# A Mamba and mixture-of-experts layer: experts computed on sorted token tiles, scan states turned on TensorE

## Chip, cores and metric

One Trainium2 chip, one of its cores. The metric is the device time of one execution in microseconds. A core has five engines with queues of their own: TensorE (PE in the profile, its weight loads PEld), VectorE (DVE), ScalarE (ACT), GpSimd (POOL) and SyncE (SP), which issues the transfers of the kernel before. They meet only through semaphores.

## The reference, cut

`x` has 4 x 1024 tokens of 256 numbers. `xn` is its layer norm. The output is `x` + a Mamba block of `xn` + a mixture of experts of `xn`:

```python
# Mamba: 512 inner channels, 16 states each, a sequence of 1024 steps
x_in, z = split(xn @ in_proj_w.T)
x_in = silu(conv(x_in) + conv_b)                     # 4 taps
dbc = x_in @ x_proj_w.T                              # delta_in, Bp, Cp
delta = softplus(delta_in @ dt_proj_w.T + dt_proj_b)
h = exp(delta * A) * h + delta * Bp * x_in           # scan over the tokens, for each state
y = sum_over_states(h * Cp) + D * x_in
mamba = (y * silu(z)) @ out_proj_w.T
# experts: 32, of which the router takes 8 a token
top_v, top_i = top_k(sigmoid(xn @ Wr + br), 8)
w = top_v / sum(top_v), zero for the other experts
down_e = (silu(xn @ Wg[e] + bg[e]) * (xn @ Wu[e] + bu[e])) @ Wd[e] + bd[e]
moe = shared_expert(xn) + sum_over_e(w[:, e] * down_e)
```

## The kernel before

The 4096 tokens are cut into 8 chunks of 512 (`CHUNKS`), two to a sequence. A chunk runs in 16 steps; step s handles state s of all 512 channels (four blocks of 128, `G`) and, beside it, two of the 32 experts (`EN`) for all 512 tokens. Every expert sees every token; the router's weights, zero for the experts not chosen, come in on TensorE as rows spread over the partitions (`p_w`, L1337).

Channels lie in the partitions. For one state VectorE multiplies `du2` (delta times x) with the row of B that TensorE has spread in `p_bc` (`inputs`, L1137), scans four blocks (`scan`, L1118), and multiplies the states with the row of C (L1160); GpSimd adds the product to `y` (`add_y`, L561). ScalarE makes the decay of each block in the one bank `p_decay` (`decay`, L758), which the scan must have read before the next is written. For an expert TensorE makes gate and up (`gate`, `up`, L1193), each factor split in a high and a low float32r part so that a product is three passes; ScalarE, GpSimd and VectorE make the hidden tile (L766 to L781, L567, L1124, L1131), GpSimd its low part (L573), TensorE the down product (`down`, L1345).

Order is written out by hand: every engine runs the same loop over chunks and steps, with places (`PLACES`) in a step where side work is slipped in. `FILLS` says which. Side work is of three kinds: of the chunk before (`post`: output projection, store), of this chunk (`own`: gate z, shared expert) and of the next (`pre`: norm, router L1269, input projection, convolution L945, B and C L1277, delta L1284 with its softplus, L1063, and its product with x, L1072). So the router and the norm of a chunk lie under the steps of the chunk before, and only chunk 0's stand ahead of the first step. All DMAs are issued by SyncE. The weights, split in parts, are stored once and then read again for each chunk (`load_gu`, `load_dn`).

```python
inputs(0); scan(0); inputs(1); scan(1); times_up(0); beside(table, ch, s, "start")
scan(2); times_weight(0); scan(3); beside(table, ch, s, "early")
hc = h * C; times_up(1); times_weight(1); beside(table, ch, s, "late")   # VectorE, one step, shortened
```

## Time and profile before

| | us |
|---|---|
| median of 3 runs (2159.05 to 2165.87) | 2161.28 |
| span of the profiled execution | 2155.8 |
| TensorE busy in it | 1892.4 |
| VectorE busy in it | 1925.6 |
| ScalarE busy in it | 1225.5 |
| GpSimd busy in it | 1484.3 |

The span runs from the first to the last instruction of one profiled execution; the runs' time has some 5.5 us more around it. Busy time is the union of an engine's instructions. DMA-issuing instructions are not in it, and a matmul's end is modelled, so that two that follow each other overlap in the records: the distance from start to start says more than a duration. A float32 matmul is two records.

### The profile page before, as it was taken

How to read it: one execution, taken by the hardware profiler on the slowest of the kernel's cores; microseconds unless marked ns; L12 is line 12 of the kernel's file. 1: busy time of each engine (PE TensorE's matmuls, PEld its weight loads, DVE VectorE, ACT ScalarE, POOL GpSimd, SP SyncE). 2: the span in 40 equal slices, each digit the busy share in tenths (PEclk: the TensorE clock that was granted, in tenths of full speed). 3: DMA queues.
4: the chain of work that ended last, by engine and by line, in shares of the span. 5: the costliest groups of instructions: out<-in, count | busy, mean ns of one | idle time of the engine just before them, and what ended most of it. 6: DMA issues, size and time to landing. Idle time of an engine off the chain costs nothing.

```text
span 2155.8 us, 25252 instructions
## 1 busy us (share of the span) xinstructions
PE 1892.4 (88%) x6625; PEld 1236.8 (57%) x6625; DVE 1925.6 (89%) x2003; ACT 1225.5 (57%) x2138; POOL 1484.3 (69%) x911
## 2 busy tenths in 40 slices
PE   6688897989979899798988989899897989979987
PEld 3356554666546655565655665556555666646654
DVE  3599999999899998899989999899989999899995
ACT  2566566555655556456555555556566555655663
POOL 0498798666766668666686667766677666876774
PEclk9898999989989899899998999999998989989998
DMA  9333333223223222223232223223222223223331
GB/s 292 120 153 140 141 157 140 101 107 121 97 98 125 99 103 110 100 99 117 104 121 100 99 99 122 93 101 125 102 107 103 99 99 129 91 101 119 128 124 54
DMA packets 65768, 250.03 MB, mean 116 GB/s; under 512 B 8666, under 2 KB 21946, under 8 KB 48842
## 3 DMA queue, kind: packets, MB, share of 16 engines
q1 hardware_dynamic: 65610, 248.25, 31.5%
q8 instruction: 60, 0.98, 0.2%
q14 instruction: 98, 0.80, 0.1%
HBM read 216.76 MB, written 44.04 MB: 121 GB/s over the span
## 4 chain that ended last, share of the span: by engine, by line
PE 35%; DVE 30%; issue 17%; POOL 8%; ACT 6%; DVEq 1%; POOLq 0%; ACTq 0%
DVE h L1118 9%; PE p_up L1193 8%; PE p_out L1345 7%; PE p_gate L1193 7%; DVE h L1137 6%; DVE act_tile L1124 4%; DVE hc L1160 4%; PE p_side L1193 4%; POOL act_tile L567 3%; PE p_side L1284 3%; DVE scratch L945 3%; ACT p_decay L758 2%; POOL y L561 2%; PE p_side L1225 2%; POOL hid_lo L573 2%
## 5 line engine op out<-in xcount | busy, mean ns | idle before, releaser
L1118 DVE TENSOR_TENSOR_SCAN h<-p_decay,h_last,h 128x512 f32<-128x512 f32 x512 | 655.1, 1280 | 55.2 <-ACT p_decay L758 38.9
L561 POOL TENSOR_TENSOR y<-y,hc 128x1024 f32<-128x1024 f32 x256 | 616.4, 2408 | 112.1 <-DVE hc L1160 78.0
L758 ACT ACTIVATE p_decay<-delta,a_neg 128x512 f32<-128x512 f32 x512 | 352.0, 687 | 431.5 <-DVE h L1118 426.5
L567 POOL TENSOR_TENSOR act_tile<-act_tile,gate_in 128x512 f32<-128x512 f32 x256 | 338.7, 1323 | 351.5 <-ACT act_tile L773 351.5
L1193 PE MATMUL p_up<-xnT,w_gu 128*128 128x512 f32 x1536 | 467.8, 444 | 61.1 <-DVE act_tile L1124 60.7
L1193 PE MATMUL p_gate<-xnT,w_gu 128*128 128x512 f32 x1536 | 431.3, 418 | 12.1 <-ACT gate_in L768 11.2
L1193 PEld LDWEIGHTS p_up<-xnT,w_gu 128*128 128x128 f32 x1536 | 300.2, 207 | 193.5 <-DVE act_tile L1124 109.8
L573 POOL TENSOR_TENSOR hid_lo<-act_tile,hid_hi 128x512 fp32r<-128x512 f32 x256 | 353.0, 1379 | 77.1 <-ACT hid_hi L781 77.0
L1345 PE MATMUL p_out<-hid_hi,w_dn 128*128 128x512 f32 x1024 | 381.1, 414 | 0.2 <-POOL hid_lo L573 0.2
L1193 PEld LDWEIGHTS p_gate<-xnT,w_gu 128*128 128x128 f32 x1536 | 289.4, 196 | 119.1 <-issue 31.3
L1137 DVE TENSOR_TENSOR h<-du,p_bc 128x1024 f32<-128x1024 f32 x256 | 307.6, 1202 | 9.3 <-issue 5.7
L1160 DVE TENSOR_TENSOR hc<-h,p_bc 128x2048 f32<-128x2048 f32 x128 | 292.2, 2283 | 8.3
L1345 PEld LDWEIGHTS p_out<-hid_hi,w_dn 128*128 128x128 f32 x1024 | 207.2, 202 | 57.5 <-issue 6.6
L766 ACT ACTIVATE act_tile<-p_gate,half_gate_b 128x512 f32<-128x512 f32 x256 | 173.2, 676 | 99.2 <-PE p_gate L1193 50.7
L1345 PE MATMUL p_out<-hid_lo,w_dn 128*128 128x512 f32 x512 | 210.3, 411 | 0.0
L1124 DVE SCALAR_TENSOR_TENSOR act_tile<-p_up,up_b,act_tile 128x512 f32<-128x512 f32 x256 | 188.0, 734 | 6.3 <-POOL act_tile L567 6.3
L781 ACT ACTIVATE hid_hi<-act_tile 128x512 fp32r<-128x512 f32 x256 | 159.2, 622 | 58.0 <-DVE act_tile L1131 56.7
L1131 DVE SCALAR_TENSOR_TENSOR act_tile<-act_tile,p_w 128x512 f32<-128x512 f32 x256 | 172.7, 675 | 17.5 <-PE p_w L1337 3.9
L768 ACT ACTIVATE gate_in<-p_gate,gate_b 128x512 f32<-128x512 f32 x256 | 173.7, 678 | 0.0
L773 ACT ACTIVATE act_tile<-act_tile 128x512 f32<-128x512 f32 x256 | 159.2, 622 | 0.0
L1337 PE MATMUL p_w<-rows,pick 8*128 8x512 f32 x256 | 128.5, 502 | 16.4 <-DVE act_tile L1131 15.9
L945 DVE SCALAR_TENSOR_TENSOR scratch<-x_pad,conv_w,scratch 128x512 f32<-128x512 f32 x96 | 112.6, 1173 | 33.8 <-ACT scratch L651 16.6
(128 smaller groups left out, 1854.8 us busy)
## 6 DMA issues: line engine op xcount, KB each, us to landing
w_gu<-gu_store SPq DMA_DIRECT2D x112, 1024.0 KB, 5.4
w_dn<-dn_store SPq DMA_DIRECT2D x112, 512.0 KB, 3.3
gu_store<-w_gu SPq DMA_DIRECT2D x16, 1024.0 KB, 3.9
gu_store<-in_w_gu SPq DMA_DIRECT2D x4, 2048.0 KB, 21.7
w_gu<-gu_store SPq DMA_DIRECT2D x16, 512.0 KB, 4.0
dn_store<-w_dn SPq DMA_DIRECT2D x16, 512.0 KB, 4.7
x_ln<-in_x SPq DMA_DIRECT2D x9, 512.0 KB, 4.7
dn_store<-in_w_dn SPq DMA_DIRECT2D x4, 1024.0 KB, 24.7
```

The lines of the kernel that those rows point to most:

```text
L561: pool.tensor_tensor(y[:, blocks, :], y[:, blocks, :], hc[:, blocks, :], ALU.add)\
L567: pool.tensor_tensor(act_tile[j][:, :], act_tile[j][:, :], gate_in[j][:, :], ALU.mult)\
L573: pool.tensor_tensor(hid_lo[j][:, :], act_tile[j][:, :], hid_hi[j][:, :].bitcast(F32), ALU.subtract).then_inc(s_hid_lo, 1)
L758: act.activation(p_decay[:, :], delta[ch.half][:, g, :], ACT.Exp, scale=a_neg[:, s * G + g:s * G + g + 1]).then_inc(s_decay, 1)
L768: act.activation(gate_in[j][:, :], p_gate[:, :], ACT.Identity, bias=gate_b[:, s * EN + j:s * EN + j + 1]).then_inc(s_gate_in, 1)
L945: dve.scalar_tensor_tensor(out=conv[g % 2], in0=tile[:, tap:tap + T], scalar=conv_w[:, g, tap:tap + 1], in1=conv[g % 2], op0=ALU.mult, op1 ...
L1118: dve.tensor_tensor_scan(h[:, g, :], p_decay[:, :], u_in[:, g, :], h_last[:, s, g:g + 1], ALU.mult, ALU.add).then_inc(s_scan, 1)
L1124: dve.scalar_tensor_tensor(out=act_tile[j][:, :], in0=p_up[:, :], scalar=up_b[:, s * EN + j:s * EN + j + 1], in1=act_tile[j][:, :], op0=AL ...
L1137: dve.tensor_tensor(u_in[:, blocks, :], du2[:, blocks, :], all_blocks(p_bc, 2), ALU.mult)\
L1160: dve.tensor_tensor(hc[:, :, :], h[:, :, :], all_blocks(p_bc), ALU.mult).then_inc(s_hc, 1)
L1193: mm = pe.matmul(out[:, :], w, x, start=(start and at == 0), stop=(stop and at == len(passes) - 1))
L1345: mm = pe.matmul(p_out[m][:, :], w_dn[k][:, part, j, m * P:(m + 1) * P], hid[:, :], start=False, stop=(last and part == 1))
```

## The change

All eight chunks are normed and routed first, in rounds, before any step. `route` counts for each expert the tokens that chose it, rounds up to tiles of 128 and gives each token-expert pair a slot. In steps 0 to 35 GpSimd scatters the normed rows (with router weights and token number, 290 numbers) to their slots in HBM, 8 indirect DMAs a step: 256 of 128 rows and 32 that fill the spare slots. There are always 288 tiles. In steps 38 to 121 they are computed two at a time (a pair: `gate_up`, `down`), in plain float32: SyncE loads rows, weights of the tile's expert, the weight column and the token numbers; TensorE turns the rows; the down product comes out with tokens in the partitions, ScalarE scales it, and GpSimd adds it by an indirect DMA to the output (the first tile of a pair) or to `odd_sum` (the second). The output begins as a copy of x; at the end one DMA adds `odd_sum` to it. An add waits for the last one on its target.

The scan still has channels in the partitions, but its result is turned: TensorE transposes the four blocks of a state to tokens in the partitions (`turn_h`, 16 transposes a step), and VectorE multiplies them with C, now a number per partition, and adds them to `y` in one operation (`add_y`). In chunks 0 and 1 the scan's input is made on ScalarE in the turned layout and turned back on TensorE (`make_uT`, `turn_u`); from chunk 2 on GpSimd makes it (`make_u`) from a row of B that a DMA has spread over the partitions. Two banks hold decay or input. The input, shared and output projections are plain float32 in place of three float32r passes. The products of the shared expert's down matrix and of the biases are folded in the output projection. `SIDE` takes the place of `FILLS`, with places 1 to 3 in a step; the loops are unrolled.

The core of the diff (routing, projections and softplus are left out, as are most removed lines):

```diff
+TILES = 288
+PAIRS = TILES // 2
+TURNED = 2
+SPREAD_PER_STEP = 8
+FIRST_MOE = 38
+W_RING = 6
+X_RING = 4
+COL_RING = 8
+LAST_MOE = 122
+U_SLOTS = 6
+U_HALVES = 3
...
+def pairs_in(n):
+    span = LAST_MOE - FIRST_MOE
+    at = min(max(n - FIRST_MOE, 0), span)
+    upto = min(max(n + 1 - FIRST_MOE, 0), span)
+    return list(range(at * PAIRS // span, upto * PAIRS // span))
...
+            def load_pair(q):
...
+                if q >= X_RING:
+                    sp.wait_ge(S["x_turned"], q - X_RING + 1)
+                slots = slot_store[2 * q * P:(2 * q + 2) * P, :].rearrange("(t p) r -> p t r", p=P)
+                sp.dma_start(xt[q % X_RING], slots[:, :, 0:DM]).then_inc(S_xt[q % X_RING], 16)
+                k = q % COL_RING
+                for j in range(2):
+                    tile = 2 * q + j
+                    expert = sp.value_load(tile_expert[0:1, tile:tile + 1], min_val=0, max_val=NE - 1)
+                    w = tile % W_RING
+                    if tile >= W_RING:
+                        sp.wait_ge(S["down"], (tile - W_RING) // 2 + 1)
+                    sp.dma_start(w_tile[w], io["expert_w"][bass.ds(expert, 1), :, :].rearrange("o p c -> p (o c)"))\
+                      .then_inc(S_w[w], 16)
+                    if j == 0 and q >= COL_RING:
+                        sp.wait_ge(S["y_rows"], 2 * (q - COL_RING) + 2)
+                    sp.dma_start(w_col[:, k, j:j + 1], slot_store[tile * P:(tile + 1) * P, bass.ds(expert + W0, 1)],
+                                 allow_slow_non_contiguous=True).then_inc(S_col[k], 16)
+                if q >= COL_RING:
+                    for j in range(2):
+                        sp.wait_ge(S_added[j], 16 * (adds_before[2 * (q - COL_RING) + j] + 1))
+                sp.dma_start(token_of[:, k, :], slots[:, :, ID_COL], allow_slow_non_contiguous=True)\
+                  .then_inc(S_no[k], 16)
...
+                pool.indirect_dma_start(
+                    slot_store[:, :], bass.IndirectOffsetOnAxis(ap=slot_of[:, at:at + 1], axis=0),
+                    rows[j % 2][:, t, :], None).then_inc(S_spread[j % 2], 16)
...
+            def spread_some(n):
+                for at in range(SPREAD_PER_STEP * n, SPREAD_PER_STEP * (n + 1)):
+                    if at < NE:
+                        spread_spare(at)
+                    elif at < NE + CHUNKS * TT * TOPK:
+                        spread(at - NE)
...
+            def add_tile(tile):
+                q, j = divmod(tile, 2)
+                k = q % COL_RING
+                pool.wait_ge(S["y_rows"], tile + 1)
...
+                wait(pool, S_added[j], 16 * adds_before[tile])
+                if j == 0:
+                    pool.wait_ge(S_no[k], 16 * (q // COL_RING + 1))
+                pool.indirect_dma_start(
+                    (io["out"], odd_sum)[j][:, :],
+                    bass.IndirectOffsetOnAxis(ap=token_of[:, k, j:j + 1].bitcast(U32), axis=0),
+                    y_rows[q % 2][:, j, :], None, compute_op=ALU.add).then_inc(S_added[j], 16)
...
+            def make_u(n, half):
+                c, k = n // NS, n % 3
+                m = 2 * n + half
+                if n == TURNED_STEPS:
+                    pool.wait_ge(S["u"], G * TURNED_STEPS)
+                if half == 0:
+                    pool.wait_ge(S_b[k], 16 * b_loads(n))
+                pool.wait_ge(S["du"], 2 * c + half + 1)
+                back = m - U_HALVES
+                if back // 2 >= TURNED_STEPS:
+                    pool.wait_ge(S["scan"], G * (back // 2) + 2 * (back % 2) + 2)
+                blocks = slice(2 * half, 2 * half + 2)
+                area_at = (m % U_HALVES) * 2
+                pool.tensor_tensor(u_area[:, area_at:area_at + 2, :], du[:, blocks, :],
+                                   b_all[k].rearrange("p (o t) -> p o t", o=1).broadcast_to([P, 2, T]),
+                                   ALU.mult).then_inc(S["uP"], 1)
...
+            for n in range(ALL_STEPS):
+                c, s = divmod(n, NS)
+                if n >= 1 and (n - 1) // NS % 2 == 0:
+                    keep_h(n - 1)
+                if n + 1 < ALL_STEPS and not turned((n + 1) // NS):
+                    make_u(n + 1, 0)
+                spread_some(n)
+                q = down_pair(n - 1, 1)
+                if q is not None:
+                    add_tile(2 * q)
+                    add_tile(2 * q + 1)
+                beside(table, c, s, 1)
+                if n + 1 < ALL_STEPS and not turned((n + 1) // NS):
+                    make_u(n + 1, 1)
+                q = down_pair(n, 0)
+                if q is not None:
+                    add_tile(2 * q)
+                    add_tile(2 * q + 1)
...
+                act.activation(u_area[:, m % U_SLOTS, :], du[:, t, :], ACT.Copy, scale=bcT[c % 2][:, t, s:s + 1])\
+                   .then_inc(S["uT"], 1)
...
+            def make_decay(n, g):
+                c, s = divmod(n, NS)
+                m = G * n + g
+                if m % (G * NS) == 0:
+                    act.wait_ge(S["delta"], c + 1)
+                wait(act, S["scan"], m - 1)
+                target = decay_sb[:, g % 2, :] if turned(c) else p_u[g % 2][:, :]
+                act.activation(target, delta[c % 2][:, g, :], ACT.Exp, scale=a_neg[:, s * G + g:s * G + g + 1])\
+                   .then_inc(S["decay"], 1)
...
+            def gate(q):
+                act.wait_ge(S["gu"], q + 1)
+                wait(act, S["gated"], q - 1)
+                act.activation(gate_tanh[q % 2], p_gu[:, 0:2 * NI], ACT.Tanh, scale=0.5).then_inc(S["gate_tanh"], 1)
+            def take_xg(q):
+                act.wait_ge(S["x_turned"], q + 1)
+                wait(act, S["gu"], q - 1)
+                act.activation(xgT[q % 2].rearrange("p k t -> p (k t)"), p_x[:, :], ACT.Copy).then_inc(S["xgT"], 1)
+            def take_down(q):
+                act.wait_ge(S["down"], q + 1)
+                act.wait_ge(S_col[q % COL_RING], 32 * (q // COL_RING + 1))
+                for j in range(2):
+                    if q >= 2:
+                        act.wait_ge(S_added[j], 16 * (adds_before[2 * q - 4 + j] + 1))
+                    act.activation(y_rows[q % 2][:, j, :], p_dn[:, j * DM:(j + 1) * DM], ACT.Copy,
+                                   scale=w_col[:, q % COL_RING, j:j + 1]).then_inc(S["y_rows"], 1)
...
+            def scan(n, g):
+                c, s = divmod(n, NS)
+                dve.wait_ge(S["decay"], G * n + g + 1)
+                if turned(c):
+                    dve.wait_ge(S["u"], G * n + g + 1)
+                    decay, u = decay_sb[:, g % 2, :], p_u[g % 2][:, :]
+                else:
+                    m = 2 * n + g // 2
+                    if g % 2 == 0:
+                        dve.wait_ge(S["uP"], 2 * (n - TURNED_STEPS) + g // 2 + 1)
+                    decay, u = p_u[g % 2][:, :], u_area[:, (m % U_HALVES) * 2 + g % 2, :]
...
+                dve.tensor_tensor_scan(h[n % 2][:, g, :], decay, u, initial, ALU.mult, ALU.add).then_inc(S["scan"], 1)
+            def add_y(n, t):
+                c, s = divmod(n, NS)
+                dve.wait_ge(S["hT"], TT * n + t + 1)
+                if s == 0:
+                    dve.wait_ge(S["got"], turn[f"Dx{t}", c] + 1)
+                    if t == 0:
+                        dve.wait_ge(S["got"], turn["bcT", c] + 1)
+                else:
+                    dve.wait_ge(S["y"], TT * (n - 1) + t + 1)
+                tile = y[c % 2][:, t, :]
+                dve.scalar_tensor_tensor(out=tile, in0=p_h[t % 2][:, :], scalar=bcT[c % 2][:, t, NS + s:NS + s + 1],
+                                         in1=tile, op0=ALU.mult, op1=ALU.add).then_inc(S["y"], 1)
+            def gated_up(q):
+                dve.wait_ge(S["gate_tanh"], q + 1)
+                wait(dve, S["hid"], q)
+                dve.scalar_tensor_tensor(out=gated, in0=gate_tanh[q % 2], scalar=1.0, in1=p_gu[:, 0:2 * NI],
+                                         op0=ALU.add, op1=ALU.mult).then_inc(S["gated"], 1)
+                dve.wait_ge(S["gated"], q + 1)
+                wait(dve, S["down"], q - 1)
+                dve.tensor_tensor(hid[q % 2], gated, p_gu[:, 2 * NI:4 * NI], ALU.mult).then_inc(S["hid"], 1)
...
+            for n in range(ALL_STEPS):
+                c, s = divmod(n, NS)
+                scan(n, 0)
+                if n >= 1:
+                    add_y(n - 1, 0)
+                scan(n, 1)
+                if n >= 1:
+                    add_y(n - 1, 1)
+                if gu_pair(n - 1, 1) is not None:
+                    gated_up(gu_pair(n - 1, 1))
+                beside(table, c, s, 1)
+                scan(n, 2)
+                if n >= 1:
+                    add_y(n - 1, 2)
+                if gu_pair(n, 0) is not None:
+                    gated_up(gu_pair(n, 0))
+                beside(table, c, s, 2)
+                scan(n, 3)
+                if n >= 1:
+                    add_y(n - 1, 3)
...
+            def turn_h(n, t):
+                pe.wait_ge(S["scan"], G * (n + 1))
+                wait(pe, S["y"], TT * n + t - 1)
+                for g in range(G):
+                    mm = pe.transpose(p_h[t % 2][:, g * P:(g + 1) * P], h[n % 2][:, g, t * P:(t + 1) * P], ident[:, :])
+                mm.then_inc(S["hT"], 1)
+            def turn_u(n, g):
+                m = G * n + g
+                pe.wait_ge(S["uT"], TT * (n + 1))
+                wait(pe, S["scan"], m - 1)
+                for t in range(TT):
+                    slot = (TT * n + t) % U_SLOTS
+                    mm = pe.transpose(p_u[g % 2][:, t * P:(t + 1) * P], u_area[:, slot, g * P:(g + 1) * P], ident[:, :])
+                mm.then_inc(S["u"], 1)
...
+                for i in range(2):
+                    for k in range(KM):
+                        at = (2 * i + k) * NI
+                        mm = pe.matmul(p_gu[:, i * 2 * NI + j * P:i * 2 * NI + (j + 1) * P], w[:, at:at + NI],
+                                       xgT[q % 2][:, k, j * P:(j + 1) * P], start=False,
+                                       stop=(j == 1 and i == 1 and k == 1), skip_group_check=True)
...
+            def down(q):
+                pe.wait_ge(S["hid"], q + 1)
+                wait(pe, S["y_rows"], 2 * q)
+                for j in range(2):
+                    mm = pe.matmul(p_dn[:, j * DM:(j + 1) * DM], hid[q % 2][:, j * P:(j + 1) * P],
+                                   w_tile[(2 * q + j) % W_RING][:, GU_COLS:W_COLS], start=True, stop=True)
+                mm.then_inc(S["down"], 1)
...
+                if n >= 1:
+                    turn_h(n - 1, 0)
+                    turn_h(n - 1, 1)
+                if turned(c):
+                    turn_u(n, 2)
+                beside(table, c, s, 1)
+                if first is not None:
+                    gate_up(first, 0)
+                if n >= 1:
+                    turn_h(n - 1, 2)
+                if first is not None:
+                    gate_up(first, 1)
+                if turned(c):
+                    turn_u(n, 3)
+                if n >= 1:
+                    turn_h(n - 1, 3)
+                if first is not None and first + 1 < PAIRS:
+                    turn_tokens(first + 1)
+                if down_pair(n, 0) is not None:
+                    down(down_pair(n, 0))
+                beside(table, c, s, 2)
+                if turns and not new_chunk:
+                    turn_u(n + 1, 0)
+                if second is not None:
+                    gate_up(second, 0)
+                beside(table, c, s, 3)
+                if turns and not new_chunk:
+                    turn_u(n + 1, 1)
+                if second is not None:
+                    gate_up(second, 1)
+                    if second + 1 < PAIRS:
+                        turn_tokens(second + 1)
+                    if down_pair(n, 1) is not None:
+                        down(down_pair(n, 1))
+                if gu_pair(n + 1, 0) == 0:
+                    turn_tokens(0)
+                for place_no in range(4, 7):
+                    beside(table, c, s, place_no)
+                if turns and new_chunk:
+                    turn_u(n + 1, 0)
+                    turn_u(n + 1, 1)
```

## Rows read from the trace of the kernel before

**Rows 1.** The page, part 1: busy us, share of span and instructions.
```profile
PE 1892.4 (88%) x6625; PEld 1236.8 (57%) x6625; DVE 1925.6 (89%) x2003; ACT 1225.5 (57%) x2138; POOL 1484.3 (69%) x911
```

**Rows 2.** By stretch: length, busy per engine (count), PE clock, DMA share, GB/s.
```profile
730.00:990.00 260.00, 232.87 (x828) 153.38 (x827) 239.60 (x249) 150.06 (x264) 179.10 (x110) 0.94 0.29 106
350.00:360.00 10.00, 5.71 (x13) 3.60 (x13) 9.84 (x7) 5.22 (x10) 8.28 (x5) 0.71 0.37 154
0.00:70.00 70.00, 44.23 (x125) 23.17 (x126) 27.28 (x67) 15.92 (x32) 7.99 (x14) 0.90 0.87 269
```

**Rows 3.** Groups by form: out<-in xcount | busy us, mean ns | idle before.
```profile
L1118 DVE TENSOR_TENSOR_SCAN h<-p_decay,h_last,h 128x512 f32<-128x512 f32 x512 | 655.1, 1280 | 55.2 <-ACT p_decay L758 38.9
L1137 DVE TENSOR_TENSOR h<-du,p_bc 128x1024 f32<-128x1024 f32 x256 | 307.6, 1202 | 9.3 <-issue 5.7 <-PE p_bc L1353 2.9 <-DVE h_last L1106 0.7
L1160 DVE TENSOR_TENSOR hc<-h,p_bc 128x2048 f32<-128x2048 f32 x128 | 292.2, 2283 | 8.3
L1124 DVE SCALAR_TENSOR_TENSOR act_tile<-p_up,up_b,act_tile 128x512 f32<-128x512 f32 x256 | 188.0, 734 | 6.3 <-POOL act_tile L567 6.3
L925 DVE SCALAR_TENSOR_TENSOR z_gate<-z_tanh,p_side 128x512 f32<-128x512 f32 x32 | 21.8, 682 | 19.8 <-ACT z_tanh L671 19.8
L561 POOL TENSOR_TENSOR y<-y,hc 128x1024 f32<-128x1024 f32 x256 | 616.4, 2408 | 112.1 <-DVE hc L1160 78.0 <-ACT y L624 33.9
L510 POOL TENSOR_TENSOR rstd<-var_eps,minus_half 128x4 f32<-128x4 f32 x8 | 8.3, 1034 | 0.7
```

**Rows 4.** Groups by form: side work on VectorE.
```profile
L945 DVE SCALAR_TENSOR_TENSOR scratch<-x_pad,conv_w,scratch 128x512 f32<-128x512 f32 x96 | 112.6, 1173 | 33.8 <-ACT scratch L651 16.6 <-ACT x_pad L645 15.0
...
L945 DVE SCALAR_TENSOR_TENSOR scratch<-x_pad,conv_w,scratch x96: 750/754/2321, 34.2 to 1787.3; 128x512 f32<-128x512 f32 x96
...
L1063 DVE TENSOR_TENSOR delta<-delta,scratch 128x2048 f32<-128x2048 f32 x8 | 26.3, 3294 | 2.4 <-ACT scratch L712 2.4
L1072 DVE TENSOR_TENSOR du<-delta,xs 128x2048 f32<-128x2048 f32 x8 | 24.7, 3087 | 0.9
```

**Rows 5.** Timeline of TensorE: start us, length us, engine, line, operation, xcount.
```profile
67.93 3.70 PE L1284 MATMUL p_side<-xs,dt_fused 128*128 128x512 f32 x8 [1.35 <-ACT delta L697]
...
957.98 1.08 PE L1269 MATMUL p_side<-router_w,xnT 128*128 128x32 f32 x8
...
959.32 1.08 PE L1269 MATMUL p_side<-router_w,xnT 128*128 128x32 f32 x8
...
977.11 0.60 PE L1244 MATMUL p_side<-ident,o_area 128*128 128x128 f32 x4
977.63 0.50 PE L1337 MATMUL p_w<-rows,pick 8*128 8x512 f32 x1
...
1057.09 1.67 PE L1193 MATMUL p_gate<-xnT,w_gu 128*128 128x512 f32 x6
1058.59 0.40 PE L1345 MATMUL p_out<-hid_hi,w_dn 128*128 128x512 f32 x1
```

**Rows 6.** The longest wait (us in total, times, longest), and the page's chain.
```profile
ACT p_decay L758 <- DVE h L1118: 426.5, 292, 6.8
...
PE 35%; DVE 30%; issue 17%; POOL 8%; ACT 6%; DVEq 1%; POOLq 0%; ACTq 0%
```

**Rows 7.** Timeline: an issue on SyncE's queue (127 more for this tile).
```profile
1003.84 0.33 SPq L335 DMA_DIRECT2D w_dn<-dn_store  x1
```

**Rows 8.** DMA issues: xcount, KB each, median us from issue to landing.
```profile
w_dn<-dn_store SPq DMA_DIRECT2D x112, 512.0 KB, 3.3
...
dn_store<-in_w_dn SPq DMA_DIRECT2D x4, 1024.0 KB, 24.7
```

**Rows 9.** Groups by form: norm and routing, the first and last of fifteen.
```profile
L874 DVE BATCH_NORM_STATS2 stats<-x_ln 128x6 f32<-128x256 f32 x32 | 11.2, 412 | 5.5 <-SPq L327 5.5
...
L1001 DVE TENSOR_TENSOR aff_top<-aff_top,aff_inv 128x128 f32<-128x128 f32 x8 | 10.2, 1269 | 0.0
```

2099 lines of the change are left out of this document (1063 added, 1036 removed), and 13 rows, old and new, of tables (FILLS, SIDE).

## The prediction

> **What bounds the kernel now.** I read four views in this order: the busy shares, the busy times by stretch, the groups of instructions, the waits. Over the whole span TensorE and VectorE are both near nine tenths busy [rows 1], so no idle engine is waiting to be filled. By stretch it is sharper: in the 260 us of a typical chunk (730 to 990) VectorE is busy 239.6 us, TensorE 232.9, GpSimd 179.1, ScalarE 150.1 [rows 2]. A chunk has 16 steps, so a step takes 16.25 us of which VectorE works 15.0. The ratio, 16.25 / 15.0 = 1.08, is what the coupling of two nearly full engines costs; I use it again. The groups [rows 3] say what VectorE's 15 us are: four scans at 1.28 us, two input products at 1.20, one product with C at 2.28, four expert products near 0.7. ScalarE's longest wait is for the scan to give back its one decay bank [rows 6]; it isn't the bound. The chain of waits agrees: TensorE 35%, VectorE 30%, "issue" 17% [rows 6]. So a change pays only as far as it takes work from TensorE and VectorE together.
>
> **What the change does to TensorE.** The reader needs four spacings from the timeline [rows 5]. A float32 product of 512 columns appears as two records; eight records take 3.70 us, so one product takes 0.87 us net of the drain. A float32 product with 128x128 weights and few columns is set by the loading: the router's five per token tile repeat after 1.34 us, 0.27 us each. A transpose takes (977.63 - 977.11) / 4 = 0.13 us. Six float32r products take 1.50 us to the next instruction, 0.25 each.
> Before, every expert sees every token: 32 experts x 32 token tiles = 1024 tiles. After, 288 tiles are computed whatever the router chooses, 3.6 times fewer. A pair of tiles costs two bias products (0.26), eight float32 products of 128 columns (8 x 0.27 = 2.16), four transposes (0.53) and two down products of 256 columns (2 x 0.47): 3.9 us. 144 pairs lie in 84 steps (38 to 121), 1.71 a step, two in five steps of seven. Turning the states costs 16 transposes a step, 2.1 us; in the first 32 steps the scan input is turned too, 2.1 more. A chunk's other work is 40 products of 512 columns (35 us), 24 of 256 (11), 28 transposes (4) and 16 small products (4): 54 us, 3.4 a step. A step with pairs averages 2.1 + 6.7 + 3.4 = 12.2 us.
>
> **What it does to VectorE.** Gone: input products, C products, expert products on whole chunks. There stay four scans, 5.12 us; four additions of a turned state (PSUM and SBUF operand, a per-partition scalar, as the 0.734 us group [rows 3]), 2.94. Each pair of tiles adds two operations of 256 columns: the 0.68 us group less 256 columns at the 1.06 ns a column that lies between the products of 1024 and 2048, all [rows 3], 0.42 each, 0.85 together. Side work: twelve convolution taps at 0.75 to 1.17, eight gates at 0.68, the sums and products of 2048 at 3.1 to 3.3 [rows 4], together about 26 us a chunk, 1.6 a step. That is 8.06 + 1.6 = 9.65 us without pairs, 11.1 with.
>
> **GpSimd and the DMA.** From chunk 2 on, GpSimd multiplies two halves of 1024 a step, 2 x 2.41 = 4.8 us [rows 3]; about 1.1 us of side work and 0.1 of keeping states come to it. New are 288 scattering DMAs, eight a step in steps 0 to 35, and 288 adding ones, 3.4 a step. No DMA of before is issued by GpSimd, so their price on the engine, c, is bounded: from below by an issue on SyncE's queue, 0.33 us [rows 7]; from above by 2.4 us, the longest regular GpSimd operation [rows 3]. I take 1.2, near the 1.03 us of a GpSimd instruction on four elements [rows 3], which its data can't account for. The first 32 steps then cost GpSimd 8 x 1.2 + 1.1 = 10.7 us, about VectorE's 9.65 x 1.08 = 10.4; steps with pairs cost it 6.0 + 3.43 x 1.2 = 10.1, beside 14 elsewhere. The adds wait for their predecessor on the same target. Behind a waiting add stand make_u of the next step and the side work, and VectorE's scan waits for make_u. Its landing time is bounded by 3.3 us for 512 KB and 24.7 us for a DRAM copy [rows 8]; a target is touched about every 7 us, so up to some 7 us it is hidden.
> The Trainium skill (DMA: Bandwidth & Descriptors, Anatomy of one DMA — SWDGE (gpsimd) path) gives a GpSimd DMA about 2.0 us plus its bytes over 436 GB/s, most of it the write receipt and generation only "small, variable". No trace here shows it; by that estimate c would be small and the sum some 20 us lower.
> SyncE gets six DMAs and two register loads a pair; at 0.33 us an issue [rows 7] these are hidden. The weights, 768 KB a pair, were before 1.5 MB a step; bytes don't bind (106 GB/s in a chunk [rows 2]).
>
> **The sum.** Steps with pairs: I went through the 16 steps with the placement of the side work and took the larger of the two engines each time. With two pairs TensorE has 9.7 us + side work (up to 8.4, in the step of the output projection), VectorE 9.8 + side work (up to 4.5, the convolution): the maxima sum to 222 us, 13.9 a step. With one pair 177 us, 11.0. Weighted 5 to 2: 13.1; times 1.08: 14.1. 84 x 14.1 = 1184.
> Steps 0 to 31: GpSimd's 10.7 x 32 = 342. Steps 32 to 35 have spreads and products on GpSimd, 9.6 + 4.8 + 0.2 = 14.6 each, and two more at 10.4: 79. Steps 122 to 127, without the next chunk's work: 9.3 x 6 = 56.
> Before the steps, all eight chunks are normed and routed. The fifteen VectorE groups from the statistics to the weighing, the first and last in [rows 9], sum to 81 us for eight chunks; chunk 0's own side work adds 19, the sorting about 27 (a scan of 1024, some six passes of 1024 at 1.2, 32 maxima, some 25 small ones), the first load 6, turning chunk 0's input 6. These were spread under the old steps and now nothing hides them; with some 27 for handoffs 166 us. Before, the stretch up to the first steps was about 70 to 80 us [rows 2].
> The end: four transposes with gating, two output halves and a last adding DMA, 28 us; the 4 MB addition of the odd tiles runs beside the last steps.
> 166 + 342 + 79 + 1184 + 56 + 28 = 1855 us of span. The profiled execution spans 2155.8 us, the median of the runs is 2161.3, 5.5 more; so I say 1860 us.
>
> **Rivals.** (A) The engines couple better than in the old kernel, c is at its lower end: 32 x 9.65 + 6 x 9.65 + 84 x 13.1 + 50 + 22 + 140 for the start = 1680. For it: banks of decay, state and scan input are doubled, where one decay bank made ScalarE wait 426 us [rows 6]. Against: a pair's chain goes through four engines in order.
> (B) **Slower: GpSimd's DMA price.** At c = 2.4 the first 32 steps take 20.3 us (650), the next six 121, steps with pairs 14.2: 166 + 650 + 121 + 1193 + 84 = 2214, with 5.5 some 2220. Place: spread in steps 0 to 35. It decides from c = 2.25, where the sum reaches 2161. For it: GpSimd's operations are slow, 2.41 us where VectorE takes 1.20. Against: a thing that touches 128 indices should not cost what 1024 elements cost.
> The Trainium skill (SBUF — State Buffer, SBUF: two separate sides) warns that a GpSimd DMA of 620 ns took 3100 beside a VectorE copy in two-port mode; by that c = 3.1 everywhere the estimate would be about 2630. Here few VectorE operations are of that kind, and no run shows it.
> (C) **Slower: the chain of adds.** If an add lands only after 10 us, a step with pairs lasts 1.71 x 11.2 = 19.2 and the sum is 2290. It decides from about 9 us. Against: 512 KB landed in 3.3 us [rows 8].
> That the change doesn't do what it says I give no case: the 288 tiles are fixed. TensorE's clock is a small risk: in a stretch with TensorE busy 5.7 of 10 us it was granted 0.71, against 0.94 in a full one [rows 2]; the first 32 steps keep it about 7.6 of 10.4 us.
>
> **Chances.** Forecast (1700 to 2060) 0.62; A 0.16; B 0.10; C 0.08; 0.04 for none of these. Faster 0.83, same 0.02, slower 0.15; 0.3% is about what a measurement of this kernel can tell from no change. The range reaches below A's price for side work that evens out further (TensorE's mean of 12.2 in place of 13.1: 75 us), and up to 2150, just under where B decides: 1650 to 2150.
>
> **What would show it.** By stretch: 150 to 180 us before the first scan, about 10.7 us a step in chunks 0 and 1, 14 with pairs. GpSimd's instructions about 1.2 us apart where eight spreads follow each other; the add's waits short. TensorE's transposes 0.13 us, its expert products 0.27. Wrong if VectorE's scans wait for make_u (then B or C), or if a step with pairs is over 16 us with neither engine full (a chain I haven't seen).

## The result, and the profile after

The changed kernel takes 2208.8 us (median of 4 runs, 2208.0 to 2214.6); the kernel before took 2160.2 us beside it. The ratio is 1.022 with an interval of 1.020 to 1.024: slower, where 1860 us and faster were forecast. The page of the changed kernel, part 1, and the head of its chain of waits; they answer to [rows 1] and the chain in [rows 6]:

```profile
PE 1581.6 (72%) x8172; PEld 1197.9 (54%) x8172; DVE 1360.5 (62%) x1894; ACT 921.2 (42%) x1698; POOL 1369.3 (62%) x982
...
PE 31%; issue 16%; POOL 13%; DVE 12%; DMA 6%; ACT 5%; DVEq 0%; POOLq 0%; ACTq 0%; SPq 0%
```

The work did shrink: VectorE has 565 us less to do than before and TensorE 311 less. But no engine is full any more. By stretch (columns as in [rows 2]): before the first scan, steps 0 to 31, steps 38 to 121 (those with pairs of expert tiles):

```profile
0.00:192.80 192.80, 121.72 (x394) 74.94 (x395) 96.69 (x369) 43.43 (x81) 38.25 (x57) 0.72 0.47 159
...
192.80:568.70 375.90, 249.59 (x1343) 176.04 (x1342) 279.49 (x306) 227.16 (x366) 277.02 (x285) 0.86 0.33 112
658.50:2122.60 1464.10, 1108.84 (x6026) 874.69 (x6025) 883.71 (x1104) 607.99 (x1185) 945.42 (x562) 0.87 0.64 146
```

The third line is the miss. In 1464 us the busiest engine works 1109, and TensorE is granted 0.87 of its clock where a full chunk of before had 0.94. A stage is taken here from the first scan of one step to that of another:

| stage | predicted us | measured us |
|---|---|---|
| before the first scan | 166 | 192.8 |
| steps 0 to 31 | 342 | 375.9 |
| steps 32 to 37 | 79 | 89.8 |
| steps 38 to 121 | 1184 (14.1 each) | 1464.2 (17.4 each) |
| steps 122 to the end | 84 | 84.1 |

280 of the 352 us that the span of 2206.7 lies above the sum are in the steps with pairs. The groups that answer to the prices taken from [rows 3] and bounded by [rows 7, 8]: the addition of a turned state, GpSimd's product, the adding and the scattering DMAs, and their landing.

```profile
L1205 DVE SCALAR_TENSOR_TENSOR y<-p_h,bcT,y 128x512 f32<-128x512 f32 x512 | 375.7, 734 | 291.9 <-PE p_h L1457 291.3
L600 POOL TENSOR_TENSOR u_area<-du,chosen_b 128x1024 f32<-128x1024 f32 x192 | 525.4, 2798 | 39.7 <-DVE du L1156 15.4
L576 POOL DMA_INDIRECT out_y<-y_rows,token_of x144 | 237.2, 1647 | 433.8 <-ACT y_rows L846 396.4
...
L548 POOL DMA_INDIRECT slot_store<-row_ring,slot_of x256 | 252.1, 985 | 74.9 <-issue 74.1
...
L576 POOL DMA_INDIRECT odd_sum<-y_rows,token_of x144 | 226.9, 1576 | 50.2 <-issue 41.3
L1193 DVE TENSOR_TENSOR_SCAN h<-p_u,u_area 128x512 f32<-128x512 f32 x192 | 233.3, 1215 | 31.0 <-POOL u_area L600 31.0
```

```profile
slot_store<-row_ring,slot_of POOLq DMA_INDIRECT x256, 2.5
...
out_y<-y_rows,token_of POOLq DMA_INDIRECT x144, 4.1
```

VectorE's addition has the price assumed. GpSimd's product takes 2.80 us where 2.41 was taken, and an adding DMA 1.58 to 1.65 where 1.2 was. Even so VectorE's scans hardly wait for GpSimd (31 us in this group, none in the one with a starting state). Of the waits in steps 38 to 121 (us in total, times, longest), these bear on the argument:

```profile
POOL out_y L576 <- ACT y_rows L846: 394.6, 98, 13.3
...
DVE area L1211 <- ACT area L833: 280.2, 84, 8.6
PE p_gu L1485 <- DVE area L1215: 263.9, 98, 10.1
...
PEld p_gu L1485 <- ACT area L838: 180.9, 48, 10.5
...
POOL odd_sum L576 <- DMA odd_sum<-y_rows,token_of: 7.7, 8, 1.4
```

TensorE (L1485, the first product of a pair) waits for VectorE (L1215, the hidden values of the pair before), because there is one PSUM bank for gate and up products. VectorE (L1211) waits for ScalarE's tanh of the gates (L833). The weight load of the same product waits for ScalarE too, for its copy of the next pair's turned tokens (L838), which stands right behind the tanh. So the question is why ScalarE is late with the two. A timeline of one such place, in step 4 of chunk 4 (a long step, 28.7 us), in order of time:

```profile
1192.96 1.16 PE L1493 MATMUL p_gu<-area 128*128 128x128 f32 x8
...
1194.39 1.06 PE L1493 MATMUL p_gu<-area 128*128 128x128 f32 x8
...
1197.03 1.88 PE L1360 MATMUL p_side<-xnT,in_w 128*128 128x512 f32 x4
...
1198.94 0.60 ACT L679 ACTIVATE z_tanh<-p_side 128x512 f32<-128x512 f32 x1 [5.73 <-PE p_side L1360]
1199.44 0.69 ACT L827 ACTIVATE p_u<-delta,a_neg 128x512 f32<-128x512 f32 x1
1200.05 0.37 ACT L833 ACTIVATE area<-p_gu 128x256 f32<-128x256 f32 x1
1200.31 0.60 ACT L838 ACTIVATE area<-p_x 128x512 f32<-128x512 f32 x1
...
1200.45 0.42 DVE L1211 SCALAR_TENSOR_TENSOR area<-area,p_gu 128x256 f32<-128x256 f32 x1 [5.11 <-ACT area L833]
1200.91 0.42 DVE L1215 TENSOR_TENSOR area<-area,p_gu 128x256 f32<-128x256 f32 x1
...
1201.48 0.76 PE L1485 MATMUL p_gu<-expert_of,expert_b 64*128 64x256 f32 x2 [2.57 <-DVE area L1215]
1202.17 2.07 PE L1493 MATMUL p_gu<-area 128*128 128x128 f32 x8
1204.04 3.62 PE L1360 MATMUL p_side<-xnT,in_w 128*128 128x512 f32 x4
```

The pair's products end at 1195.45. (Four of them are eight records of 1.06 us, 0.27 each, as priced.) Its tanh could start then, but ScalarE's queue has the side work of place 2 ahead of it (L679), which waits 5.73 us for TensorE's own side work (L1360), which stands behind the pair's products in TensorE's queue. So the tanh runs at 1200.05 and the copy behind it. TensorE idles for 2.57 us, and what follows runs at half the clock: the eight products take 2.07 us where the same group took 1.16 at 1192.96, the input projection 3.62 where it took 1.88. The windows of just after and just before show the granted clock, 0.50 and 1.00:

```profile
1201.40:1207.50 6.10, 6.02 (x15) 3.76 (x16) 2.31 (x3) 1.45 (x3) 2.74 (x2) 0.50 0.42 84
1189.30:1198.90 9.60, 8.26 (x45) 5.46 (x42) 5.58 (x8) 1.94 (x4) 5.47 (x3) 1.00 0.72 172
```

Over all 84 first pairs of a step, the median from the end of the products to the tanh is 3.77 us.

### The profile page after: what moved, and what is told of

Its sections match the earlier page's. It is cut to its first block, busy times and chain, and to the rows that moved or that the text cites. A ratio compares the mean times of both kernels' runs of the same rounds, so it can differ in the third digit from the quotient of the medians.

```text
span 2206.7 us, 28148 instructions
## 1 busy us (share of the span) xinstructions
PE 1581.6 (72%) x8172; PEld 1197.9 (54%) x8172; DVE 1360.5 (62%) x1894; ACT 921.2 (42%) x1698; POOL 1369.3 (62%) x982
## 4 chain that ended last, share of the span: by engine, by line
PE 31%; issue 16%; POOL 13%; DVE 12%; DMA 6%; ACT 5%; DVEq 0%; POOLq 0%; ACTq 0%; SPq 0%
PE p_gu L1493 9%; POOL u_area L600 6%; DMA out_y<-y_rows,token_of 5%; DVE h L1193 4%; PE p_h L1457 4%; POOL slot_store L548 4%; PE p_dn L1503 3%; PE p_side L1360 3%; DVE y L1205 2%; PE p_side L1351 2%; PE p_gu L1485 2%; PE p_x L1475 2%; DVE scratch L1126 1%; DVE area L1211 1%; PE p_side L1370 1%
## 5 line engine op out<-in xcount | busy, mean ns | idle before, releaser
L1205 DVE SCALAR_TENSOR_TENSOR y<-p_h,bcT,y 128x512 f32<-128x512 f32 x512 | 375.7, 734 | 291.9 <-PE p_h L1457 291.3
L600 POOL TENSOR_TENSOR u_area<-du,chosen_b 128x1024 f32<-128x1024 f32 x192 | 525.4, 2798 | 39.7 <-DVE du L1156 15.4
L576 POOL DMA_INDIRECT out_y<-y_rows,token_of x144 | 237.2, 1647 | 433.8 <-ACT y_rows L846 396.4
L827 ACT ACTIVATE p_u<-delta,a_neg 128x512 f32<-128x512 f32 x384 | 264.4, 689 | 384.5 <-DVE h L1193 383.7
L1457 PE MATMUL p_h<-ident,h 128*128 128x128 f32 x2048 | 334.6, 303 | 87.2 <-DVE h L1193 71.9
L1493 PE MATMUL p_gu<-area 128*128 128x128 f32 x2304 | 388.2, 324 | 0.0
L1493 PEld LDWEIGHTS p_gu<-area 128*128 128x128 f32 x2304 | 349.1, 232 | 34.2 <-issue 20.4
L1457 PEld LDWEIGHTS p_h<-ident,h 128*128 128x128 f32 x2048 | 273.6, 158 | 134.3 <-DVE h L1193 103.0
L548 POOL DMA_INDIRECT slot_store<-row_ring,slot_of x256 | 252.1, 985 | 74.9 <-issue 74.1
L1485 PE MATMUL p_gu<-expert_of,expert_b 64*128 64x256 f32 x288 | 76.5, 350 | 264.4 <-DVE area L1215 263.9
L1193 DVE TENSOR_TENSOR_SCAN h<-p_u,h_kept,u_area 128x512 f32<-128x512 f32 x192 | 244.9, 1275 | 1.7 <-issue 1.7
L1485 PEld LDWEIGHTS p_gu<-expert_of,expert_b 64*128 64x128 f32 x288 | 48.5, 210 | 339.7 <-ACT area L838 180.9
L1211 DVE SCALAR_TENSOR_TENSOR area<-area,p_gu 128x256 f32<-128x256 f32 x144 | 60.1, 417 | 280.2 <-ACT area L833 280.2
L1360 PE MATMUL p_side<-xnT,in_w 128*128 128x512 f32 x256 | 143.0, 687 | 14.9 <-DVE z_gate L1103 11.5
## 6 DMA issues: line engine op xcount, KB each, us to landing
slot_store<-spare_row SPq DMA_DIRECT2D x1, 4640.0 KB, 17.4
```

What stands on the lines that cost most here:

```text
L548: pool.indirect_dma_start(slot_store[:, :], bass.IndirectOffsetOnAxis(ap=slot_of[:, at:at + 1], axis=0), rows[j % 2][:, t, :], None).then_ ...
L576: pool.indirect_dma_start((io["out"], odd_sum)[j][:, :], bass.IndirectOffsetOnAxis(ap=token_of[:, k, j:j + 1].bitcast(U32), axis=0), y_row ...
L600: pool.tensor_tensor(u_area[:, area_at:area_at + 2, :], du[:, blocks, :], b_all[k].rearrange("p (o t) -> p o t", o=1).broadcast_to([P, 2, T]),
L827: act.activation(target, delta[c % 2][:, g, :], ACT.Exp, scale=a_neg[:, s * G + g:s * G + g + 1])\
L1193: dve.tensor_tensor_scan(h[n % 2][:, g, :], decay, u, initial, ALU.mult, ALU.add).then_inc(S["scan"], 1)
L1205: dve.scalar_tensor_tensor(out=tile, in0=p_h[t % 2][:, :], scalar=bcT[c % 2][:, t, NS + s:NS + s + 1], in1=tile, op0=ALU.mult, op1=ALU.add ...
```

## The experiments

Theory S: ScalarE's order is the loss. Rivals: G, GpSimd's queue of adding DMAs; C, the side work alone is already a chain too long for its price; later T (TensorE's own limit), D, V and others, named where they arise. All times are medians; a ratio is to the kernel before. Stage times are worked out from the starts of scans as above.

**e1: the tanh ahead of the side work.**

```
 make_uT(n + 1, 2) ...
-beside(table, c, s, 2)
-if turns and not new_chunk: make_uT(n + 1, 3)
-elif not turns and more: make_decay(n + 1, 0)
+if not turns and more: make_decay(n + 1, 0)
 if early is not None:
     gate(early); take_xg(early + 1)
+beside(table, c, s, 2)
+if turns and not new_chunk: make_uT(n + 1, 3)
```

> Alone changed: ScalarE's order in a step. The decay of the next step's block 0, the tanh of the first pair and the copy of its turned tokens now stand ahead of the side work of place 2. Theory S (ScalarE's order: the tanh of the first pair stands behind side work that itself waits for TensorE, so the one bank of gate and up products comes free late): TensorE's wait for the hidden values before the second pair, 264 us in the steps with pairs, falls to half or less, these steps from 17.4 us to about 15.5, the time from 2209 to about 2050 us (2000 to 2100). Theory G (GpSimd's queue of adding DMAs holds everything up): within 20 us of 2209. Theory C (the steps without pairs' work are already long, the side work is a chain of its own): under 60 us of gain.

2034.4 us, ratio 0.941 [0.939, 0.943]. Steps with pairs 15.33 us. Their windows line and the same waits:

```profile
663.60:1951.50 1287.90, 1038.68 (x6020) 821.18 (x6018) 898.70 (x1104) 615.11 (x1185) 939.28 (x562) 0.92 0.72 166
```

```profile
PE p_gu L1485 <- DVE area L1215: 143.6, 67, 9.8
...
DVE area L1211 <- ACT area L833: 55.1, 84, 1.4
```

VectorE's wait fell from 280 to 55 us, TensorE's from 264 to 144. TensorE's busy time fell by 70 us for about as many instructions, at a clock of 0.92. From products to tanh the median is now 0.04 us. One reordering turns the change from slower into faster; S holds, though TensorE's wait fell to a little over half, where S had half or less. The weight load's wait for the copy fell as well, from 181 to 43 us.

**e9 and e10: which half of e1.** e9 moves only the decay, e10 only `gate(early)` and `take_xg(early + 1)`.

> Half of e1: on ScalarE only the decay of the next step's block 0 stands ahead of the side work of place 2; the tanh of the first pair and the copy of the tokens stay behind it. Theory S (what counts is the tanh, because the next gate and up products wait for the bank that it reads): nearly nothing of e1's 174 us, 2180 to 2209. Rival D (what counts is the decay, because VectorE's first scan of the next step waits for it): most of it, 2030 to 2080.

2169.8 us, ratio 1.004 [1.002, 1.006].

> The other half of e1: only the tanh of the first pair and the copy of the next tokens stand ahead of the side work of place 2, the decay stays behind it. Theory S: nearly all of e1's gain, 2030 to 2060. Rival D: nearly nothing, 2180 to 2209.

2035.9 us, ratio 0.942 [0.940, 0.944]. The tanh and the copy behind it bring all of it. The decay alone brings 39 us, more than S allowed, but adds nothing once these two stand ahead. No run moved the tanh without the copy, and the trace of the changed kernel says that it could have won little: at the 60 first pairs with a second behind them the copy ended 0.42 us (median) before the hidden values, and at 16 of them after. So both were late together.

**e2: without the adding DMAs** (`add_tile` returns at once, and nobody waits for it).

> Left out: the 288 adding DMAs of the expert tiles, and the waits for them; everything else stays, so the output lacks the experts. Theory G (GpSimd's adds at 1.6 us each, their landing of 4 us and their wait for ScalarE stand ahead of make_u and of the side work on GpSimd): steps with pairs fall from 17.4 to about 14, the time to about 1930 us. Theory S (ScalarE's order): the adds are off the path but for the step with the logarithm; under 60 us of gain, about 2170.

2142.8 us: 66 us, a little over the 60 that S allowed and far from the 280 of G. GpSimd's 395 us of waiting were not what held the others up: gone altogether, they gave back a sixth of themselves.

**e3: without the pairs** (`pairs_in` returns an empty list).

> Left out: all work of the 144 pairs of expert tiles (loads, turning, products, adds); the sorting and the scattering stay. Steps 38 to 121 then hold only the scan, the turned states and the side work. The prediction priced these at VectorE's 9.65 x 1.08 = 10.4 us: 2209 - 84 x (17.4 - 10.4) = about 1620 us. Theory S and theory G both say this holds, 1600 to 1680: the loss is in how the pairs are woven in. Theory C (the side work is a chain of its own through four engines, and the step was priced too low without any pair): 12 us a step or more, 1750 us or more.

1582.5 us. The window of steps 38 to 121:

```profile
664.90:1502.70 837.80, 542.74 (x2301) 339.22 (x2300) 764.91 (x819) 381.81 (x616) 497.39 (x281) 0.81 0.12 33
```

The time is below the 1600 to 1680 expected, with 9.97 us a step, a little under the 10.4 priced: C falls. The pairs cost (1464.2 - 837.8) / 144 = 4.35 us each in the changed kernel, where the forecast had (14.1 - 10.4) / 1.71 = 2.2. TensorE's busy time for one is (1109 - 543) / 144 = 3.9 us there: two nearly full engines were to overlap, and a pair went on top instead.

**e4: GpSimd's side work ahead of the adds** (`beside(table, c, s, 1)` and the second `make_u` moved ahead of `add_tile`, likewise place 2; the output's adds of steps 3 and 4 stay).

> Alone changed: GpSimd's order in a step. The second half of make_u and the side work (the gating of x, the rest of the softplus) stand ahead of the adding DMAs, where the adds stood first. Theory G: the adds' waits for ScalarE (395 us in the steps with pairs) no longer hold up other engines; the steps of the gating and the softplus (7 to 14 of a chunk) get 1 to 3 us shorter, the time about 2120 to 2160 us. Theory S: only the wait for the softplus (32 us) goes, 2180 to 2209.

2193.4 us (2177.4 to 2203.4): 15 us, in the range of S.

**e5, e6, e7: more of the orders.** e5 adds to e1 two moves on ScalarE (`take_xg(late + 1)` ahead of `make_decay(n, 2)`, `make_decay(n, 3)` ahead of place 1). e6 adds to e1 the order of e4 and, for the scatters, this; e7 has all.

```
-spread_some(n)            # eight, ahead of place 1
+beside(table, c, s, 1); make_u(n + 1, 1)
+spread_some(n, 0)         # four
+...
+beside(table, c, s, 2)
+spread_some(n, 1)         # four
```

> The change of e1, and two more on ScalarE: the copy of the late pair's successor's turned tokens ahead of the decay of block 2, and the decay of block 3 ahead of the side work of place 1. Theory S2 (ScalarE's order still holds up TensorE and VectorE: TensorE's wait for the hidden values is still 144 us and its weight load's wait for the tokens 43 us in the steps with pairs): 30 to 60 us below e1, about 1990. Theory T (TensorE, 1039 of 1288 us busy in these steps, is the limit now, and what is left over is its own serial order): within 15 us of e1's 2034.

2038.5 us: no gain.

> The change of e1, and GpSimd's order changed: side work ahead of the adding and of the scattering DMAs, the eight scattering DMAs of a step in two groups of four behind it. Theory G2 (in the first 32 steps the side work of the softplus and the gating stands behind eight scatters, 10 us, which makes the steps 8, 10 and 14 of chunks 0 and 1 up to 27 us long): steps 0 to 31 fall from 378 to about 342 us as predicted; with the adds behind the side work another 20 to 30 us in the steps with pairs; about 1970. Theory T: these steps are long for another reason (the logarithm's own chain through four engines): under 20 us, about 2020.

2015.1 us: 19 us, which is what T had for the total. Steps 0 to 31 fall from 378.4 to 364.2, steps with pairs from 1287.9 to 1275.4.

> The changes of e5 and e6 together. If both theories S2 and G2 hold, the gains add: about 1930 us, with steps with pairs near the 14.1 us that the prediction had. If TensorE is the limit: 2000 or more.

2015.4 us, as e6. S2 falls: on top of e1 these two moves on ScalarE win nothing. G2 holds for the first 32 steps, at less than half the size expected.

**e8: e1 without the adding DMAs.**

> The change of e1, and left out: the 288 adding DMAs of the expert tiles and the waits for them. In the first order of ScalarE this gave 66 us. Theory G (the adds were hidden behind ScalarE's order and come to the fore once that is mended): 100 us or more, about 1920. Theory T: 30 to 70 us, 1970 to 2000; most of it because make_u, stretched to 2.80 us beside the adds, goes back to 2.39.

1950.7 us: 84 us below e1, between G and T. Steps with pairs 14.34 us.

**e11 and e12: pairs laid off the heavy steps.**

```
+ONE_PAIR = (3, 4, 7, 8, 14)
 def pairs_in(n):
-    return list(range(at * PAIRS // span, upto * PAIRS // span))
+    at = sum(pairs_of(m) for m in range(n))   # pairs_of: 1 in these (of chunk 7 in step 4 alone), else 2
+    return list(range(at, at + pairs_of(n)))
```

> The change of e1, and the pairs laid otherwise on the steps 38 to 121: one pair in the steps with most side work (3, 4, 7, 8 and 14 of a chunk, 24 steps), two in the others, where before every third or fourth step had one whatever else it held. Theory P (a step takes the larger of its engines' sums; the prediction's sum over the steps was 13.1 us where TensorE's mean is 12.2): 40 to 80 us below e1, about 1970. Theory L (a pair costs its own round through four engines, some 3 us wherever it lies): within 15 us of e1's 2034.

2070.2 us, slower than e1.

> The changes of e6 (ScalarE's and GpSimd's order) and the pairs laid as in e11. Theory P: 40 to 80 us below e6, about 1955. Theory L: within 15 us of e6's 2015.

2031.9 us, slower than e6. In chunks 3 to 6, which hold about as many pairs either way (108 and 109), e11 takes 1007.9 us and e1 1000.3: the placing gave nothing, and P falls. The two ends got longer too: chunk 2 from step 38 on from 149.9 to 157.9 us with 17 pairs either way, chunk 7 up to step 121 from 137.7 to 153.1 with 19 pairs in place of 18. Why was not taken apart. L, which allowed 15 us, does not hold either.

**e13, e14, e15: the other half of the loop, VectorE's order.** In the trace of e1, the late pair of step 85 and what follows it, in order of time:

```profile
1405.43 1.27 DVE L1193 TENSOR_TENSOR_SCAN h<-p_u,h_kept,u_area 128x512 f32<-128x512 f32 x1
...
1405.65 0.38 ACT L833 ACTIVATE area<-p_gu 128x256 f32<-128x256 f32 x1 [0.29 <-PE p_gu L1493]
...
1407.39 0.75 DVE L1205 SCALAR_TENSOR_TENSOR y<-p_h,bcT,y 128x512 f32<-128x512 f32 x1 [0.69 <-PE p_h L1457]
...
1408.06 1.27 DVE L1193 TENSOR_TENSOR_SCAN h<-p_u,h_kept,u_area 128x512 f32<-128x512 f32 x1
...
1409.25 0.73 DVE L1205 SCALAR_TENSOR_TENSOR y<-p_h,bcT,y 128x512 f32<-128x512 f32 x1
...
1409.89 0.41 DVE L1211 SCALAR_TENSOR_TENSOR area<-area,p_gu 128x256 f32<-128x256 f32 x1
...
1410.34 0.42 DVE L1215 TENSOR_TENSOR area<-area,p_gu 128x256 f32<-128x256 f32 x1
...
1410.90 0.76 PE L1485 MATMUL p_gu<-expert_of,expert_b 64*128 64x256 f32 x2 [2.68 <-DVE area L1215]
```

The tanh ends at 1406.03, and VectorE takes it up at 1409.89, after an addition, a scan and an addition. TensorE starts 0.14 us after the hidden values, having waited 2.68. It is so at nearly all such places: of the 59 late pairs with a successor, the median from tanh to VectorE is 3.86 us, and behind 57 of them TensorE starts within 0.3 us. The edit, alone (e13), with e1 (e14), with e6 (e15):

```
 scan(n, 0)
+if gu_pair(n - 1, 1) is not None:
+    gated_up(gu_pair(n - 1, 1))
 add_y(n - 1, 0); scan(n, 1); add_y(n - 1, 1)
-if gu_pair(n - 1, 1) is not None:
-    gated_up(gu_pair(n - 1, 1))
```

> Alone changed against the changed kernel: VectorE's order at the head of a step. The two operations that make the late pair's hidden values stand behind the first scan, where two additions and a second scan stood between (0.73 + 1.2 + 0.73 = 2.7 us). ScalarE's order is the unmended one. Theory V (in the trace of e1 VectorE begins them 3.86 us after the late pair's tanh has ended, and TensorE's next gate and up products start 0.15 us after them, so TensorE waits for VectorE's order there): up to 2.7 us in each of 60 steps, 60 to 140 us, about 2110. Theory T (TensorE has other work to do then, and its wait goes elsewhere): under 30 us, about 2195.

2125.5 us, ratio 0.983 [0.980, 0.986]: 83 us.

> The changes of e1 and e13 together. Theory V: 60 to 140 us below e1's 2034, about 1940, and steps with pairs at 14.1 us as the prediction had. Theory T: within 20 us of 2034.

1971.7 us, ratio 0.913 [0.910, 0.915]: 63 us below e1. Steps with pairs and their wait:

```profile
662.50:1874.70 1212.20, 1014.97 (x6029) 798.55 (x6028) 899.45 (x1104) 610.22 (x1185) 933.86 (x558) 0.93 0.77 175
```

```profile
PE p_gu L1485 <- DVE area L1215: 50.0, 25, 9.9
```

14.43 us a step, where 14.1 was predicted. The median from tanh to VectorE is 0.03 us in these pairs. V holds, at the low end of its 60 to 140 us. At all 59 late pairs it is now the copy for the next pair that ends last, 0.19 us (median) behind the hidden values; moving it forward was tried on e1 alone (e5), not here.

> The changes of e6 (ScalarE's and GpSimd's order) and e13. Theory V: 60 to 140 us below e6's 2015, about 1920. Theory T: 1995 or more.

1975.4 us, 40 us below e6, which is less than V had, and no gain over e14: 14 us won in steps 0 to 31 (364.1), 27 lost with pairs (1239.5 against 1212.2). The adds come later there; that this is the cause was not shown.

**e16: the adds write in place of adding** (`compute_op=ALU.add` left out).

> The change of e14, and the 288 adding DMAs write their rows in place of adding them; so the tokens' other experts are lost. Same bytes, same waits, same count. Theory A (it is the adding, 1.58 us on GpSimd where a scatter of a tile takes 0.985, that costs the 83 us between e1 and e8): GpSimd's time for one falls to about 1.0 us, make_u to near 2.4 us, and half or more of the 83 us comes back, 40 to 60 us below e14. Rival N (the number of indirect DMAs and their waits, not the adding): within 15 us of e14.

1908.5 us: 63 us below e14. Its groups, and below them GpSimd's product in e8:

```profile
L600 POOL TENSOR_TENSOR u_area<-du,chosen_b 128x1024 f32<-128x1024 f32 x192 | 459.9, 2408 | 45.7 <-issue 18.5
L576 POOL DMA_INDIRECT out_y<-y_rows,token_of x144 | 145.7, 1012 | 298.2 <-ACT y_rows L846 247.2
```

```profile
L588 POOL TENSOR_TENSOR u_area<-du,chosen_b 128x1024 f32<-128x1024 f32 x192 | 457.7, 2390 | 469.9 <-DVE h L1183 389.2
```

A holds: it is the adding, though the DMAs' time on GpSimd, its stretched products and their landing (5.0 us in e14, 3.8 here, medians) were not told apart. The DMA costs GpSimd 1.01 us where adding took 1.61, and make_u is back at 2.41 where it took 2.81 beside the adds of e14.

**e17: a third buffer for the pairs' rows** (`y_rows[q % 3]`, the wait for the pair three before). **e18: e17, and place 1 ahead of the scatters in chunks 0 and 1** (`if turned(c): beside(table, c, s, 1)` ahead of `spread_some(n)`).

> The change of e14, and three buffers for the rows of the pairs on their way to the adding DMAs where there were two. Theory L (a pair's rows can be taken from PSUM only when the adds of the pair two before have landed, some 4 us after the issue; TensorE's wait for that, 56 us in 15 times, is then on the path): 20 to 50 us below e14's 1972. Rival N (the adds are late because GpSimd itself is late with its stretched make_u, and a buffer more moves the wait only): within 10 us of 1972.

1972.4 us: nothing. TensorE's wait for the rows hardly changed (56.5 us in e14, 49.5 here), so L falls: a third buffer does not help.

> The change of e17, and in the first 32 steps GpSimd's side work of place 1 ahead of the eight scatters (in the steps with pairs its order stays as it was). As in e6, which took steps 0 to 31 from 378 to 364 us: 10 to 14 us below e17. If the second gain of e6 (adds behind the side work) was the larger one: nothing.

1955.3 us, ratio 0.903 [0.901, 0.906]: 17 us below e17, steps 0 to 31 in 364.3. This is the fastest kernel here that leaves nothing out, 9.7% below the kernel before and 11.5% below the changed one.

## Why the prediction was wrong

The stages in us, from the profiled execution of each (last column: us a step with pairs):

| | to first scan | 0 to 31 | 32 to 37 | 38 to 121 | rest | a step |
|---|---|---|---|---|---|---|
| predicted | 166 | 342 | 79 | 1184 | 84 | 14.1 |
| changed kernel | 192.8 | 375.9 | 89.8 | 1464.2 | 84.1 | 17.43 |
| e1 (ScalarE's order) | 194.7 | 378.4 | 90.5 | 1287.9 | 85.1 | 15.33 |
| e14 (and VectorE's) | 192.7 | 377.8 | 92.0 | 1212.2 | 93.7 | 14.43 |
| e18 (and two more) | 196.8 | 364.3 | 90.5 | 1212.5 | 94.1 | 14.43 |
| e16 (e14, writes for adds) | 196.0 | 378.1 | 90.7 | 1165.0 | 82.1 | 13.87 |
| e3 (no pairs) | 196.7 | 378.4 | 89.8 | 837.8 | 78.2 | 9.97 |

**The step that failed: the coupling.** The work of the engines was sized well. TensorE was given 12.2 x 84 = 1025 us in the steps with pairs; it is busy 1015 in e14, and 1109 in the changed kernel at the lower clock. VectorE was given 932 and is busy 884. A step without pairs was given 10.4 us and takes 9.97. What failed is the factor 1.08, read from a chunk of before [rows 2] as what two nearly full engines lose to each other, and applied to 13.1 us. It was 17.43 / 13.1 = 1.33. That factor belonged to the old order of the queues, not to the engines; the new kernel has a loop of its own. With one bank for gate and up products, each pair runs products, tanh, two VectorE operations, next products, strictly in turn, and at each handoff the operation stands in a queue behind whatever was written ahead of it. Two such places make up 252 of the 280 us by which the steps with pairs missed: the first pair's tanh, with the copy behind it, after the side work of place 2 (176 us of the stage, e1 and e10), and the late pair's hidden values behind two additions and a scan (76 more, e14). With both mended the factor is 1.10. That this is close to the one used is in part luck: the 13.1 that it multiplies was itself not borne out (below), and over TensorE's own 1015 / 84 = 12.1 us the step of e14 is a factor of 1.19. The other 72 us of the miss lie ahead of these steps. The forecast named the sign of this (over 16 us with neither engine full, a chain not seen) but gave it 0.04 with other cases. It could have been seen without a run: the diff shows one bank, and the order in each loop is written out. The Trainium skill (Perfetto Trace Analysis, Optimizing Tensor Performance, Matmuls) asks for independent groups of products to rotate through different PSUM banks, so that one is taken out while the next is computed. The trace agrees: with the one bank here, TensorE's longest wait is for that taking out (264 us). No run here gave the products a second bank, so what the bank costs apart from the orders is not shown.

**The clock** was called a small risk. In the steps with pairs 0.87 was granted against 0.93 in e14; TensorE's busy time differs by 94 us for about as many instructions. In the timeline of step 4 it came with a wait: the granted clock is 1.00 (2.4 GHz) before a wait of 2.57 us and 0.50 (1.2 GHz) behind it. That it fell for this reason elsewhere was not gone through. How much of the 252 us is the clock and how much the waits themselves was not told apart.

**The maxima per step** (13.1 where TensorE's mean is 12.2) were not borne out: e11 took pairs from the steps with most side work and the chunks got no shorter. With two pairs TensorE's own sum is 2.1 + 2 x 3.9 = 9.9 us, not 9.7.

**GpSimd's price c.** A scatter takes 0.985 us and 0.30 to the next (74.9 us of gaps in 256): c = 1.28, near the 1.2 taken; neither B's 2.4 (whose six steps add up to 118 us, not 121) nor the 3.1 beside it came. An adding DMA takes 1.58 to 1.65 with the same gap, 1.9, inside the bounds [rows 7, 3] but far from the value taken; one price was used for two kinds. It stretches make_u as well, from 2.41 [rows 3] to 2.80. Adding in place of writing costs 63 us in all (e16). The Trainium skill (DMA: Bandwidth & Descriptors, Anatomy of one DMA — SWDGE (gpsimd) path) has the generation of descriptors as "small, variable" and about 2.0 us plus bytes over 436 GB/s for the whole: for 128 rows of 1 KB or 1160 bytes an estimate of 2.3 us. The trace has 2.5 us to landing for the scatters, near it, but 4.1 for the adds, and 1 to 1.6 us on GpSimd's own queue, so for the adds and the queue the measurement decides against it.

**Landing, rival C.** 4.1 us, under the 7 us said to be hidden; GpSimd waits for an add to land 7.7 us in all (8 times, for `odd_sum`), and a third buffer gains nothing (e17). The page's chain still passes through DMAs for 6% of the span; all that the adds cost in the changed kernel is 66 us (e2).

**Steps 0 to 31:** 342 against 375.9. GpSimd is the bound, as said: 277 us busy and 71 in gaps ahead of its scatters. c at 1.28 makes 8 x 0.08 x 32 = 20 us of it, the side work behind the scatters 14 (e6, e18).

**Before the first scan:** 166 against 192.8. VectorE works 96.7 us there, less than the 81 + 19 + 27 counted; so some 96 us are waits, where 39 were counted for loads, turning and handoffs. No run took this apart. Steps 32 to 37 took 11 us more than priced; that too was not tried. The end was right to the microsecond, though in e14 it is some 10 us longer. The 5.5 us added around the span are 1.9 in the changed kernel (2208.6 against 2206.7).

**Rival A** (better coupling, 1680) asked for 13.1 us a step with pairs and c at its lower end. The fastest that leaves nothing out takes 14.43, and c is 1.28; whether a second bank would reach 13.1 is open.

## What to carry to other kernels

A coupling factor read from one kernel need not carry to another whose queues are written in another order: for each PSUM bank or buffer with a single copy, walk its round through all engines and write down what stands ahead of each hop in that engine's queue. Work that itself waits for another engine must not stand ahead of the operation that frees such a bank; moving one such group of lines was worth 8% here, and a second move of two lines 3%. When no engine is full, look at the longest waits two hops back before touching the costs.
